# A four-layer graph network in one kernel: column sums turned whole, constant matmuls moved, the decay stage's opening reordered

## The edit

`turn_sums` transposes the blocks of column sums whole (13 transposes and one matmul for 14 float32 matmuls of two columns), and VectorE reads them in place with four strided operations for one. Of the constant matmuls of the att pass 8 are put ahead of the last column sum, 3 are left behind it for 6, and 8 after `turn_sums` for 12. The drift is subtracted together with the mean, whose row sums come from one reduction made in the ode pass. The support's scale is put into its weight, so that the split has four operations for five. The parts' work is reordered, and in the first ten decay steps ScalarE makes all the weights.

```diff
+ACT_STEPS = 10
+def weights_made(q, k, c):
+    n = 2 * (q * NB + k) + c + 1
+    return n + min(n, 2 * ACT_STEPS), max(0, n - 2 * ACT_STEPS)
...
-        turned_sums = ps[:, 4 * BANK:4 * BANK + NB]
+        def turned_sums(t):
+            at = 4 * BANK + t * P if t < MID else 6 * BANK + (t - MID) * P if t < 2 * MID else 4 * BANK + MID * P
+            return ps[:, at:at + P]
...
                 columns(NB - 2)
+                pe.wait_ge(piece_read, (g + 1) * NB * 4 + 5)
+                keep_running(8 if sums else 0)
                 columns(NB - 1)
-                pe.wait_ge(piece_read, (g + 1) * NB * 4 + 5)
                 mm(bank(5, 1), zeros_b[:, :], ones_b[:, 0:1]).then_inc(colsum_psum, 1)
-                keep_running(6)
+                keep_running(3 if sums else 6)
...
-                whole, split = ident[:, 0:P:D], ident[:, 32:P:D]
-                for t in range(MID):
-                    mm(turned_sums[:, 2 * t:2 * t + 2], col_rows[:, t * P:(t + 1) * P], whole)
-                    b = MID + 1 + t
-                    mm(turned_sums[:, 2 * b:2 * b + 2], col_rows[:, D + t * P:D + (t + 1) * P], split)
-                middle = turned_sums[:, 2 * MID:2 * MID + 2]
-                mm(middle[0:D], col_rows[:, MID * P:MID * P + D], whole)
-                mm(middle[D:P], col_rows[:, 0:D], split).then_inc(colsum_t, 1)
+                for t in range(2 * MID):
+                    o = t * P + t // MID * (P // 2 - MID * P)
+                    pe.transpose(turned_sums(t), col_rows[:, o:o + P], ident)
+                pe.transpose(turned_sums(2 * MID)[0:D], col_rows[:, MID * P:MID * P + D], ident)
+                mm(turned_sums(2 * MID)[D:P], col_rows[:, 0:D], ident).then_inc(colsum_t, 1)
...
                 turn_sums(it, True)
-                keep_running(12)
+                keep_running(8)
...
# ScalarE, decay stage
-            square_part(4, 1)
...
                         act.activation(dst, bank(c, w), ACT.Relu).then_inc(relu_act, 1)
+                        if q * NB + k < ACT_STEPS:
+                            act.wait_ge(tri_done, 4 * (q * NB + k) + 2 * c + 2)
+                            dst = decay[k % 2].bitcast(I16)[:, QUART + o:QUART + o + w]
+                            act.activation(dst, bank(2 + c, w), ACT.Relu).then_inc(relu_act, 1)
                     if q == 0 and k == 0:
+                        square_part(4, 1)
                         root_part(4, 1)
-                    elif q == 0 and k == 1:
+                    elif q == 0 and k == 2:
                         early_xt(1)
-                    elif q == 0 and k == 2:
                         square_part(5, 0)
                     elif q == 0 and k == 4:
                         root_part(5, 0)
-                    elif q == 0 and k == 5:
+                    elif q == 0 and k == 6:
                         early_xt(0)
...
# VectorE
+            def drift_product(c):
+                dve.wait_ge(folded, 6 + 3 - c)
+                link(dve.tensor_tensor(of_part(scr_b, c), blocks3(early_psum(c)), of_part(cur[:, :], c), ALU.mult))
             def drift_part(c):
-                dve.wait_ge(folded, 6 + 3 - c)
                 mean = part_small(small["mean"][:, :], c)
-                link(dve.tensor_tensor(of_part(scr_b, c), blocks3(early_psum(c)), of_part(cur[:, :], c), ALU.mult))
                 link(dve.tensor_reduce(mean, of_part(scr_b, c), axis=X, op=ALU.add))
-                link(dve.tensor_scalar(mean, mean, 0.01, None, ALU.mult))
-                link(dve.tensor_tensor(of_part(scr_a, c), of_part(scr_a, c), part_spread(small["mean"][:, :], c),
-                                       ALU.subtract))
+                drift = part_small(small["dv"][:, :], c)
+                link(dve.tensor_scalar(drift, mean, 0.01, None, ALU.mult))
+                link(dve.scalar_tensor_tensor(out=mean, in0=part_small(small["rnorm"][:, :], c), scalar=1.0 / D, in1=drift,
+                                              op0=ALU.mult, op1=ALU.subtract))
+                link(dve.tensor_tensor(mean, mean, drift, ALU.add))
+                dve.tensor_tensor(of_part(scr_a, c), of_part(scr_a, c), part_spread(small["mean"][:, :], c),
+                                  ALU.subtract).then_inc(part_centred, 1)
...
-                link(dve.tensor_scalar(part, blocks3(early_psum(c)), float(1 << DECAY_SHIFT), None, ALU.mult))
-                link(dve.tensor_copy(sup[:, :, 0], part))
-                link(dve.tensor_tensor(part, part, sup[:, :, 0], ALU.subtract))
+                link(dve.tensor_copy(sup[:, :, 0], blocks3(early_psum(c))))
+                link(dve.tensor_tensor(part, blocks3(early_psum(c)), sup[:, :, 0], ALU.subtract))
...
+            link(dve.tensor_reduce(small["rnorm"][:, :], blocks3(scr_a), axis=X, op=ALU.add))
             early_evac(2, "ode")
+            drift_product(2)
             drift_part(2)
-            centre_part(2)
-            drift_part(1)
+            drift_product(1)
             var_part(3, 2)
             ready_part(3, 2)
-            centre_part(1)
...
             split_part(2)
+            drift_part(1)
...
-                    dve.wait_ge(decay_used, q * NB + k + 3)
-                    for c, (o, w) in enumerate(QUART_CHUNKS):
+                    for c, (o, w) in enumerate(QUART_CHUNKS if q * NB + k >= ACT_STEPS else ()):
+                        if c == 0:
+                            dve.wait_ge(decay_used, q * NB + k + 3)
...
                     elif q == 0 and k == 1:
+                        drift_product(0)
                         drift_part(0)
-                    elif q == 0 and k == 2:
-                        centre_part(0)
...
+            def on_column_sums(g, use):
+                dve.wait_ge(colsum_t, g + 1)
...
+                for part in range(2):
+                    v = ps[:, (4 + 2 * part) * BANK:(4 + 2 * part) * BANK + MID * P]
+                    v = v.rearrange("p (b h r z) -> p b h r z", h=2, r=2, z=32)[:, :, :, part, 0]
+                    use(v, lambda t, part=part: pairs_of(t, part, everything))
+                    rows = slice(part * D, part * D + D)
+                    v = turned_sums(2 * MID)[rows].rearrange("p (h r z) -> p h r z", h=2, r=2)[:, :, part, 0]
+                    last = use(v, lambda t, rows=rows: t[rows, 2 * MID:2 * MID + 2])
+                return last
```

More of the change, by code:

```diff
@@ L678, in _ @@
             keep_running(4)
+            pe.wait_ge(consts_made, 5)
+            pe.wait_ge(consts_cast, 4)
             support_part(2)
-            pe.wait_ge(consts_made, 5)
-            pe.wait_ge(consts_cast, 3)
             for q in range(2):
                 if q:
-                    pe.wait_ge(relu_act, 2 * NB)
-                    pe.wait_ge(relu_dve, 2 * NB)
+                    by_act, by_dve = weights_made(0, NB - 1, 1)
+                    pe.wait_ge(relu_act, by_act)
+                    pe.wait_ge(relu_dve, by_dve)
                 for b in range(4):
@@ L706, in step @@
                     for c, (o, w) in enumerate(QUART_CHUNKS):
-                        pe.wait_ge(relu_act, 2 * (q * NB + k) + c + 1)
-                        pe.wait_ge(relu_dve, 2 * (q * NB + k) + c + 1)
+                        by_act, by_dve = weights_made(q, k, c)
+                        pe.wait_ge(relu_act, by_act)
+                        if by_dve:
+                            pe.wait_ge(relu_dve, by_dve)
                         if not last_block:
@@ L1217, in _ @@
             dve.tensor_copy(ident_b[:, :], ident).then_inc(consts_cast, 1)
+            dve.tensor_scalar(W["decay_w"], W["decay_w"], float(1 << DECAY_SHIFT), None, ALU.mult).then_inc(consts_cast, 1)
             features(0, first=4)
@@ L1353, in cosine_pass, with pairs_of @@
                 prune(NB - 1)
+            def on_column_sums(g, use):
+                dve.wait_ge(colsum_t, g + 1)
+                def pairs_of(t, part, rows):
+                    v = t[rows, 2 * part * (MID + 1):2 * part * (MID + 1) + 2 * MID]
+                    return v.rearrange("p (b h) -> p b h", h=2)
+                everything = slice(0, P)
+                for part in range(2):
[6 more added lines that the diff above has]
+                return last
             def node_softmax(r, meanwhile=None):
@@ L1412, in _, with score @@
                 dve.tensor_copy(col_rows[:, SUM_COLS:2 * SUM_COLS], bank(7, SUM_COLS)).then_inc(colsum_sbuf, 1)
-                dve.wait_ge(colsum_t, 2 * it + 1)
-                link(dve.scalar_tensor_tensor(out=S["node_z"], in0=turned_sums, scalar=0.5 / N, in1=S["imp"],
-                                              op0=ALU.mult, op1=ALU.add))
+                def score(sums, of):
+                    return dve.scalar_tensor_tensor(out=of(S["node_z"]), in0=sums, scalar=0.5 / N, in1=of(S["imp"]),
+                                                    op0=ALU.mult, op1=ALU.add)
+                link(on_column_sums(2 * it, score))
                 node_softmax(2 * it)
@@ L1480, in _ @@
                     if k == KEPT_BLOCKS + 1:
```

(4 more changed lines are left out.)

## The computation

```python
for k in range(2):                                   # layer 0
    x0 = tanh(concat([adj @ x0, x0], 1) @ W0[k])
x = layernorm(x + x0)
Ax = adj @ x                                         # layer 1
x = layernorm(x + (1 - 0.1 * x - 0.01 * sum(x * Ax, axis=1, keepdims=True)))
support = x @ weight                                 # layer 2
mask = adj != 0
rank = cumsum(mask, axis=1); deg = rank[:, -1:]
k = minimum(deg, 100); pos = rank - (deg - k)
w = mask * where(pos > 0, 0.5 ** (k - pos), 0)
x = layernorm(x + w @ support + bias)
for it in range(2):                                  # layer 3, on its own copy of x
    att = softmax((Q @ edge_feat.T) * scale * H, axis=1)
    importance = 0.5 * structural + 0.5 * att.mean(axis=0)
    comp_mask = softmax(importance) >= th_comp
    edge_scores = softmax(cos * H, axis=1)           # cos of the rows kept by comp_mask
    H_pruned = H * (edge_scores >= th_edge) * comp_mask[:, None]
    edeg = maximum(H_pruned.sum(axis=0), 1e-6)       # column sums again
    ...                                              # node mask, H_pruned.T @ ..., H_pruned @ ..., Theta
```

## Baseline

| | |
|---|---|
| measured time, median | 1776.97 us |
| profiled execution: own time, span | 1778.09 us, 1776.3 us |
| busy: TensorE, VectorE, ScalarE | 1536.9, 1192.9, 683.8 us |
| chain that ended last: TensorE, VectorE, DMA | 50%, 26%, 20% |
| mean granted TensorE clock, share of full | 0.954 |
| VectorE waiting for the turned sums before `edeg` | 11.9 us in 2 waits |

### Profiler output for the unedited kernel

How to read it: one execution, slowest core, us unless ns; L and a number is a source line. 1 busy time by engine, 2 the same in 40 slices (tenths; PEclk the granted TensorE clock), 3 DMA queues, 4 the chain that set the end, 5 groups by cost and what they waited for, 6 DMA issues and landing times.

```text
span 1776.3 us, 22361 instructions
## 1 busy us (share of the span) xinstructions
PE 1536.9 (87%) x9521; PEld 617.7 (35%) x9549; DVE 1192.9 (67%) x1668; ACT 683.8 (38%) x520; POOL 4.0 (0%) x17
## 2 busy tenths in 40 slices
PE   6789998899999997777787799999997777797895
PEld 2234433334433333222232344443333222232442
DVE  0000306777505996999989798117977999989897
ACT  0000101333213665787720242015665777700441
POOL 0000000000000000000000000000000000000000
PEclk9999999999999999888889999999998888799998
DMA  9979596799799993656579999999992566599993
GB/s 404 427 283 426 231 426 233 245 341 410 304 426 392 394 378 123 221 206 228 193 297 427 420 421 425 426 426 406 381 370 77 196 228 219 179 389 425 426 426 166
DMA packets 60611, 578.29 MB, mean 326 GB/s; under 512 B 6240, under 2 KB 6496, under 8 KB 20832
## 3 DMA queue, kind: packets, MB, share of 16 engines
q1 hardware_dynamic: 60512, 576.87, 81.1%
HBM read 575.14 MB, written 1.70 MB: 325 GB/s over the span
## 4 chain that ended last, share of the span: by engine, by line
PE 50%; DVE 26%; DMA 20%; ACT 2%; issue 2%; SPq 0%; DVEq 0%; POOL 0%; ACTq 0%
PE ps L545 48%; DMA slot<-adj 10%; DVE pairs L1317 10%; DMA arena<-adj_t 7%; DVE slot L1447 7%; DVE slot L1475 3%; DMA slot<-adj_t 2%; PE ps L895 2%; DMA x_kept<-cur 1%; DVE slot L1489 1%; ACT pairs L1069 1%; DVE pairs L1270 1%; DVE hats L1489 0%; DVE hats L1475 0%; DVE pairs L1475 0%
## 5 line engine op out<-in xcount | busy, mean ns | idle before, releaser
L1317 DVE CUSTOM_DVE_ANT_1 pairs<-ps,slot 128x832 f32<-128x832 f32 x352 | 342.6, 1020 | 30.1 <-PE ps L545 14.9
L1069 ACT ACTIVATE pairs<-pairs,negmax 128x3327 f32<-128x3327 f32 x88 | 270.0, 3069 | 135.1 <-DVE negmax L1328 135.1
L545 PE MATMUL ps<-hats 64*128 64x416 f32 x832 | 225.8, 651 | 101.9 <-DVE max L1317 100.7
L545 PE MATMUL ps<-slot,cur 128*64 128x512 f32 (+1 forms) x1536 | 281.1, 515 | 28.7 <-DVE slot L1475 16.2
L545 PE MATMUL ps<-arena 64*128 64x416 f32 (+1 forms) x1072 | 207.6, 524 | 2.2 <-DVE max L1317 1.6
L1447 DVE SCALAR_TENSOR_TENSOR slot<-pairs,cut,slot 128x3327 f32<-128x3327 f32 x52 | 191.1, 3676 | 0.1
L545 PEld LDWEIGHTS ps<-slot,cur 128*64 128x64 f32 x1536 | 103.4, 137 | 202.3 <-issue 163.3
L1087 ACT ACTIVATE arena<-pairs,cut 128x3328 fp8e4<-128x3328 f32 x52 | 159.7, 3072 | 26.3 <-DVE cut L1439 26.3
L545 PEld LDWEIGHTS ps<-hats 64*128 64x128 f32 x832 | 77.8, 216 | 241.1 <-DVE max L1317 194.5
L1137 DVE COPY pairs<-ps 128x512 f32<-128x512 f32 x3 | 2.1, 692 | 195.0 <-PE ps L545 195.0
L545 PEld LDWEIGHTS ps<-arena 64*128 64x128 f32 (+1 forms) x1072 | 87.6, 175 | 122.4 <-DVE max L1317 64.1
(11 more groups left out here) (178 smaller groups left out, 1453.7 us busy)
## 6 DMA issues: line engine op xcount, KB each, us to landing
slot<-adj SPq DMA_DIRECT2D x162, 1664.0 KB, 9.2
slot<-adj_t SPq DMA_DIRECT2D x64, 1664.0 KB, 15.1
arena<-adj_t SPq DMA_DIRECT2D x26, 1664.0 KB, 23.4
arena<-adj_t SPq DMA_DIRECT2D x52, 832.0 KB, 6.5
arena<-adj SPq DMA_DIRECT2D x15, 1664.0 KB, 14.8
pairs<-adj SPq DMA_DIRECT2D x15, 1664.0 KB, 15.6
pairs<-adj_t SPq DMA_DIRECT2D x12, 1664.0 KB, 14.4
hats<-adj SPq DMA_DIRECT2D x8, 1664.0 KB, 12.5
```

Source lines behind the costliest of these rows:

```text
L545: return pe.matmul(o, l, r, start=start, stop=stop, skip_group_check=True)
L1069: act.activation(bufs[b][:, 0:N], bufs[b][:, 0:N], ACT.Exp, bias=negmax[:, b:b + 1], accum_out=rowsum[:, b:b + 1]).then_inc(exp_done, 1)
L1317: dve.tensor_tensor_reduce(out=pieces3(bufs[k % len(bufs)], c), in0=pieces_psum(piece_place(name, k, c)[0]), in1=pieces3(slot_of(name, k), ...
```

## A guess before measuring

The prediction took the decay stage's opening as bound by VectorE. Savings of 7.5 us there, 3.8 us from column sums and fewer constant matmuls, and 2.5 us in the second att pass sum to 13.8 us: 1763.5 us, between 1757.5 and 1770.5.

## On the chip

Run time went down by 1.2%.

The changed kernel takes 1755.97 us (four runs, 1755.27 to 1756.49) where the kernel before took 1777.16 us on the same chip: a ratio of 0.9884, 95% interval 0.9867 to 0.9902, or 21 us less.

A forecast was written before the change was run, and what follows sets the result against it.

The forecast's parts named there:

- the claim that savings in these two places reach the end: Where one engine waits for another, savings should reach the end, as later passes start from buffers these stages free.
- the size of the opening: Opening of the decay stage: earlier first step plus fewer waits in the next nine steps, together 7.5 us saved.
- The ways to the mask: Att passes, turned sums and constant matmuls before the mask: 0.8 and 0.3 us saved in each, 2.5 more in the second.
- The way to the first decay step: Decay opening: moving VectorE's second part behind and folding drift into the mean start the first step 3 to 4 us earlier.
- The split: Decay opening: the split loses one 0.83 us operation, perhaps 0.6 us net, as its cast now reads PSUM.
- The waits in the first nine steps: Nine steps after the first: some 6 us are waits for VectorE; 4 taken, as ScalarE's second-part root holds the second step.
- The mechanism named for the second pass: Second att pass: twelve low-clock constant matmuls outlast the mask by 3.0 us; eight, with TensorE busy during last exponential, save 2.5.
- The turned sums in the down passes: Turning 15 records for 28 saves about 1.3 us, three more small reads cost 0.5: 0.8 us saved in each place.
- The strongest way to a slower kernel: ScalarE's queue delays each of ten first steps by 1.5 us, clock drops in both att passes: 1780 us; slower chance 0.03.

## Afterwards

### Why the prediction was too cautious

**What makes the kernel faster.** The main cause is the opening of the decay stage: the tenth decay step starts 47.36 us behind the last gather of the ode pass instead of 58.49, 11.1 us earlier, and with this part of the change alone the kernel took 1764.62 us against 1778.65 (ratio 0.9928, interval 0.9910 to 0.9946). The rest comes with the column sums: with their part alone it took 1768.28 us against the same 1778.65 (ratio 0.9941, 0.9926 to 0.9956).

**Which step failed.** The direction, and the claim that savings in these two places reach the end, were right. The step that failed is the size of the opening: 7.5 us in the sum, 11.1 measured, since the sum put TensorE's clock there at nothing and took too little of TensorE's waits. The ways to the mask came out 1.3 us above their term as well. And the two cos passes, 4.7 us shorter in the traces, were put at nothing.

**The way to the first decay step was sized at 3 to 4 us, and measured 5.9.** Of these, 2.92 us are VectorE's shorter chain up to the turn of the first part. That is as the sum had it, 1.5 us from moving the second part behind and 1.5 us from folding the drift into the mean: ScalarE's idle time before the first root fell by 1.42 us, and the first part is centred 1.52 us sooner. The split also came out about as said: from its start to the first step 0.78 us are saved, against 0.6 forecast, and its rows add to 2.96 us against 3.47. The cast costs 0.82 us from PSUM where it cost 0.49 us from SBUF. The Trainium skill, "VectorE: DVE Perf Modes", section "Why PSUM operands drop a tier", says that a float32 operand in PSUM gets no fast mode; these two times agree.

What the sum lacked here is TensorE's clock, worth the other 2.16 us: from the turn of the first part to the split's start it took 3.04 us in place of 5.20. In the kernel before, TensorE waited 3.26 us for the first part, then turned it, ran constants and made the support product at 1.2 GHz, in 1.33, 1.91 and 2.34 us. In the changed kernel the wait is 0.33 us, and the same work takes 0.77, 1.03 and 1.35 us at 2.4 GHz. With only 14 more constant matmuls to fill the wait, the otherwise unchanged kernel before reached its first step 1.95 us earlier. Shortening VectorE's chain thus paid a second time, on another engine, and the rows that show it stood in the trace: four constant matmuls of 512 columns took 1.91 us there, 0.48 us each, and twelve behind the first att pass 2.76 us, 0.23 us each.

**The waits in the first nine steps were sized at 4 us, and measured 5.3.** The nine steps take 30.65 us instead of 35.92, as TensorE's waits in them fall from 6.4 us to 1.4. The prediction took 4 of about 6 us because ScalarE's root of the second part would hold the second step up. It does: that step starts 4.41 us behind the first, where the later ones take 2.91. But it is the only step held up, and the rest run at TensorE's pace. With the weights shared between both engines as before, and all else changed, the tenth step came 5.27 us later and the kernel's ratio was 0.9913 in place of 0.9884, which is 5 us. So about half of the opening's gain hangs on ScalarE, which had room, taking work off VectorE, which had none.

**The ways to the mask were sized at 4.7 us, and measured 6.0 in the traces.** The first pass gave 1.43 us against 1.1 forecast, the second 4.52 against 3.6. The mechanism named for the second pass was half right. The low clock did hold the mask up, behind the twelve constant matmuls. But the constants that keep TensorE busy during the last exponential were not needed to cure it: with the constant matmuls put back as before and the whole transposes kept, the masking came 11.6 us behind the last exponential in both passes, the clock held, and the kernel took 1757.63 us. With the constants alone moved, the clock still fell in one pass of two, and the kernel's ratio was 0.9998. What goes with the fall is the 28 records of two-column matmuls. Over the traces, the clock fell during or right behind them in 6 of 10 att passes, and in none of 10 with whole transposes there. Why they bring the fall on is not shown.

Part of the 4.52 us is luck of the traced pass. The 15.57 us of the second pass before were one draw: the same stretch took 12.5 to 14.2 us in the other passes with the sums and constants of before. The moment of the fall varied too, from 2.3 to 4.0 us behind the start of the turn. The Trainium skill, "TensorE: Matmul & The Clock Gate", Part 1, says of the clock's rise that its moment varies from run to run; here the fall varied from pass to pass. The same page, Part 4, says that transposes do not count as busy for the clock in the way that matmuls do; by that rule the clock should have been at more risk, and the ten passes without a fall show nothing of it here.

**The turned sums in the down passes were sized right.** The turn takes 1.06 us less and the reads 0.3 us more, 0.8 us net as forecast. In the first iteration it does not show, since constant matmuls at a granted clock of 0.50 stood ahead of the down pass for another 0.7 us.

**The cos passes were not in the sum at all.** They are 3.4 and 1.3 us shorter in the traces, though the change leaves their code alone. VectorE waits less for loads: 0.2 and 0.5 us in the changed kernel, 3.9 and 2.1 us before. This is no single draw, nor is it the clock, whose mean over the first cos pass was 0.85 before and after. In the four kernels with whole transposes in both places the eight cos passes took 210.08 to 210.56 us with at most 0.8 us of such waits; in the six others the twelve passes took 210.78 to 214.12 us with 0.7 to 4.2 us. The loads are not slower throughout: the median of the 22 loads of a cos pass is 6.8 to 7.0 us in both groups. But the loads that VectorE waits for are every second one of a pass. Of these, none of 88 took more than 7.25 us in the eight short passes, and 31 of 132 took 7.4 to 8.9 us in the others. One stretch in which they differ has the same issue times in two kernels: its four loads of 1664 KB landed in a median of 8.6 us, the first line below, against 7.6 us, the second (constants alone moved, then column sums alone, on two chips; transfer, queue, count, KB each, us to landing):

```profile
slot<-adj SPq DMA_DIRECT2D x4, 1664.0 KB, 8.6
```

```profile
slot<-adj SPq DMA_DIRECT2D x4, 1664.0 KB, 7.6
```

With transposes behind the att pass only, both cos passes were long (212.06 and 211.92 us), and with transposes behind the cos pass only, too; but these two kernels were traced on a chip of their own. What makes those loads land later stays open. That it lies in the program as a whole is one reading, and it is not shown.

**The strongest way to a slower kernel did not come about.** It had ScalarE delay each of the first ten steps by 1.5 us, and the clock fall in both att passes. One step was delayed, by 1.5 us, and the others were not; the clock fell in neither att pass of the changed kernel's trace.

### What to carry to other kernels

When one engine's chain is shortened, look at what the waiting engine does right after the wait: if its rows run at half the speed of the same rows elsewhere, the shorter wait pays again. Work belongs on the engine with room inside a step, and one held-up step costs little if it is the only one. A clock drop seen once in a trace is one draw: look at several passes before pricing it, and try the matmuls ahead of the drop before adding constant ones.

### What the runs showed of the hardware

Twelve float32 transposes of 128x128 take 1.53 us, 0.13 us each, and bring over 128 columns; 28 records of float32 matmuls with two columns take 2.95 to 3.05 us, 0.11 us a record. So a narrow record is hardly cheaper than a whole transpose, and each product needs two. VectorE reads the turned sums in place, columns of PSUM that lie 64 apart, in four operations that take 0.48 us together, against 0.18 us for one over 26 adjacent columns. Loads of 1664 KB took 6.3 to 10.0 us to land in the cos passes of the ten traces, with a median of 6.8 to 7.0 us in each pass; which of them were late differed between programs whose code for that pass is the same.
